# Ten dense tiles for nine, and a slot tile's VectorE work spread over six steps

## The chip, the core and the metric

The kernel runs on one core of one Trainium2 chip, as one launch. The metric is the time of one execution on the device, in microseconds (us). The engines of the core work in parallel and each runs its own list of instructions in order: TensorE (PE; its weight loads are shown as PEld), VectorE (DVE), ScalarE (ACT), GpSimd (POOL), which here issues indirect DMAs, and SyncE (SP), which issues the plain DMAs. Semaphores tie them together.

## The reference

A graph network of four layers over 4096 nodes with 128 features. The adjacency matrix `adj` (4096 x 4096, int32) holds ones with probability 0.00195, some eight in a row. Every layer normalises x, takes a ReLU, attends over the neighbours and adds the result to x.

```python
def layer0(h, adj):            # maximum over the neighbours
    return where(any(adj != 0), max over neighbours of h, 0)
def layer1(h, adj):            # attention, then two dense layers
    s = (h @ Wq) @ (h @ Wk).T - (1 - (adj > 0)) * 1e6
    M = softmax(s) @ (h @ Wv)
    return relu(relu(M @ W1 + b1) @ W2 + b2)
def layer2(h, adj):            # adj is 0 or 1, so only head 0 counts
    e = leaky_relu((h * W[0]) @ h.T + b[0], 0.2)
    return softmax(where(adj == 1, e, -9e15)) @ h
def layer3(h, adj):
    g = h @ W
    e = leaky_relu((g @ a1)[:, None] + (g @ a2)[None, :], 0.2)
    return elu(softmax(where(adj > 0, e, -9e15)) @ g)
x = x + layerN(relu(layernorm(x)), adj)     # for N = 0, 1, 2, 3
```

## The kernel before, in words

**Layer 0 and the sorting.** The kernel searches the adjacency rows for their neighbours, sorts the 4096 rows by their number of neighbours and cuts them into 32 tiles of 128 rows. Tile 0 holds the rows with the most neighbours (up to 23), tile 30 those with up to 4. Tile 31 holds rows that may have none.

**Two kinds of tile in layers 1 to 3.** A *dense tile* is computed as full attention against all 4096 columns, in 8 chunks of 512 columns. A *slot tile* gathers the rows of its neighbours: with s slots that is s indirect DMAs issued by POOL, each of one row for every partition. Before the change tiles 0 to 7 and 31 are dense (9 tiles, 72 chunks), and 23 tiles are slot tiles with 10, 10, 9, 9, 9, 9, 9, 9, 8, 8, 8, 8, 7, 7, 7, 7, 6, 6, 6, 6, 5, 5, 4 slots, 172 in all.

**Steps.** `class Plan` writes one schedule by hand, used in each of layers 1 to 3. It counts steps g, one for each dense chunk, and then some more for the last slot tiles (98 steps before). All engines loop over the same g and place their part of each tile at a fixed distance from it; nothing but this order and the semaphores says when something runs. The core of it:

- Dense chunk g: PE makes the scores in step g (`dense_scores`, L865 or L872, in layers 2 and 3 with a mask product L873). In layers 2 and 3 ACT makes the leaky part in step g (`leaky_part`, L1138). DVE adds and takes the maximum in step g+1 (`chunk_scores`, L1632). The scores have two PSUM banks, so PE's scores of chunk g+2 wait until DVE has read chunk g.
- After the eighth chunk of a tile DVE takes the row maximum (`row_maximum`, L1637), and ACT makes the exponents in two halves of 2048 columns (`exponents`, L1145). In step g PE transposes the probabilities of chunk g-11 (`transpose_probs`, L887), ACT copies them (`copy_probs`, L1153), and PE multiplies those of chunk g-12 with the values (`weigh_values`, L899). The copies have two buffers: the copy of chunk q waits until `weigh_values` of chunk q-2 is done. DVE takes the finished tile (`take`) 20 steps after the tile's first chunk.
- Slot tile k begins in step `start[k]`. POOL gathers its slots (`gather_slots`, L663) into one of three buffers, so tile k+3 waits until `weigh` of tile k is done. ACT puts its query rows into PSUM (`place_query`, L1162). DVE multiplies (`products`, L1657) and sums to scores (`scores_of`, L1667 to L1675) in step `start[k]`; ACT makes exponents (`slot_exponents`, L1170) one step later; DVE multiplies the gathered rows with them (`weigh`, L1681 and L1683) and sums (`sum_slots`, L1691) two steps after the start; `take` follows in the third. Layer 3 has no `products` and no `place_query`; its scores come from one column of the gathered rows (L1651).
- A taken tile is finished in the steps that follow (`update`, `moments`, `row_shift`, `output` on DVE, small products on PE, copies on ACT), and POOL scatters its new rows to the next layer's table (`store_row`, L631). The gathers of a layer begin when all stores of the layer before have landed.
- In layer 1 the mask of each dense tile is gathered from `adj` by POOL (`gather_mask`, L625, eleven steps before the tile's first chunk), turned into a bf16 mask by ACT (`make_mask`, L1110, four steps before), and stored for layers 2 and 3, which load it again.

In DVE's step g before the change, the order is: `take` of a dense tile, `weigh`, `chunk_scores`, `row_maximum`, `take` of a slot tile, `sum_slots`, `products` with `scores_of`, and then the finishing work.

## Time and profile before

| what | value |
|---|---|
| median of 3 runs | 1360.84 us (1360.64 to 1361.8) |
| profiled execution, its time | 1362.19 us |
| its span in the trace | 1360.4 us |
| busy share of the span: PE, DVE, ACT, POOL | 50%, 70%, 50%, 70% |
| first gather of layer 1, 2, 3 | 537.0, 826.5, 1097.3 us |
| last store of layer 1, 2, 3 | 823.4, 1094.2, 1355.9 us |

Everything before 537.0 us is layer 0, the search and the sorting. The three layers that follow share the plan, and the change is there. An engine's share of busy time is a mean over stages that differ; POOL's counts only the 0.94 to 1.0 us that each DMA instruction shows, and not the 0.3 us of issue between two of them.

### The profile page before, as it was taken

How to read it: one execution, taken by the hardware profiler on the slowest of the kernel's cores; microseconds unless marked ns; L12 is line 12 of the kernel's file. 1: busy time of each engine (PE TensorE's matmuls, PEld its weight loads, DVE VectorE, ACT ScalarE, POOL GpSimd, SP SyncE). 2: the span in 40 equal slices, each digit the busy share in tenths (PEclk: the TensorE clock that was granted, in tenths of full speed). 3: DMA queues.
4: the chain of work that ended last, by engine and by line, in shares of the span. 5: the costliest groups of instructions: out<-in, count | busy, mean ns of one | idle time of the engine just before them, and what ended most of it. 6: DMA issues, size and time to landing. Idle time of an engine off the chain costs nothing.

```text
span 1360.4 us, 14119 instructions
## 1 busy us (share of the span) xinstructions
PE 674.4 (50%) x3739; PEld 482.4 (35%) x3739; DVE 952.3 (70%) x2690; ACT 678.2 (50%) x1374; POOL 946.7 (70%) x1002
## 2 busy tenths in 40 slices
PE   0000000000000134758888765889888569989963
PEld 0000000000000022446656653566566436667653
DVE  6799869988741431767788884888787836667654
ACT  7534333341030244445766744767667447666741
POOL 1677777777676764777777656777777567777776
PEclk9999999999999999889999987899999779999985
DMA  8988877873148532645544414223233153434221
GB/s 276 336 279 269 282 239 244 282 250 111 42 135 228 114 107 53 238 146 172 177 147 135 140 39 136 84 84 115 84 84 112 42 136 86 116 84 115 53 53 46
DMA packets 101483, 199.57 MB, mean 147 GB/s; under 512 B 18260, under 2 KB 47960, under 8 KB 96792
## 3 DMA queue, kind: packets, MB, share of 16 engines
q1 hardware_dynamic: 68488, 113.26, 24.3%
q0 software_dynamic: 32912, 85.36, 23.6%
q8 instruction: 33, 0.54, 0.2%
q14 instruction: 50, 0.41, 0.1%
HBM read 172.85 MB, written 25.71 MB: 146 GB/s over the span
## 4 chain that ended last, share of the span: by engine, by line
POOL 30%; DVE 22%; issue 17%; PE 11%; DMA 9%; ACT 7%; SPq 2%; POOLq 0%; DVEq 0%; ACTq 0%
POOL adj_groups L663 15%; POOL work L602 8%; DMA work<-table,early_slots 6%; DVE rows L1389 3%; DVE work L1691 3%; PE ps_acc L899 3%; POOL work L642 3%; DVE work L1683 3%; POOL sorted_rows L612 2%; DVE score_s L1667 2%; PE ps_big L872 2%; ACT work L1145 2%; DVE work L1657 2%; POOL out_dram L631 2%; DVE work L1632 2%
## 5 line engine op out<-in xcount | busy, mean ns | idle before, releaser
L663 POOL DMA_INDIRECT adj_groups<-table,rows x516 | 489.7, 949 | 172.5 <-issue 152.1
L602 POOL DMA_INDIRECT work<-table,early_slots x256 | 244.3, 954 | 119.2 <-issue 111.5
L899 PE MATMUL ps_acc<-hs_rows,pT 128*128 128x128 f32 x1728 | 243.0, 286 | 40.9 <-ACT pT L1153 26.4
L899 PEld LDWEIGHTS ps_acc<-hs_rows,pT 128*128 128x128 f32 x1728 | 218.9, 199 | 53.8 <-ACT pT L1153 39.6
L1043 ACT ACTIVATE hT<-adj_groups,minus_half 128x4096 bf16<-128x4096 int32 x32 | 118.7, 3708 | 171.6 <-DMA adj_groups<-in_adj_dram 171.6
L1632 DVE CUSTOM_DVE_ANT_0 work<-ps_big,adj_groups 128x512 f32<-128x512 f32 x216 | 148.1, 686 | 67.2 <-ACT adj_groups L1138 46.1
L1350 DVE FIND_INDEX8 found_at<-ones,adj_groups 128x8 uint32<-128x520 int32 x256 | 176.9, 693 | 0.0
L720 PE MATMUL ps_big<-onehot_b,before_b 128*128 128x400 bf16 x2 | 0.8, 517 | 293.1 <-DVE onehot_b L1420 293.1
L1153 ACT ACTIVATE pT<-ps_big 128x512 f32<-128x512 f32 x216 | 127.7, 591 | 31.9 <-PE ps_big L887 31.6
L887 PEld LDWEIGHTS ps_big<-ident,work 128*128 128x128 f32 x864 | 111.9, 146 | 84.8 <-issue 71.8
L887 PE MATMUL ps_big<-ident,work 128*128 128x128 f32 x864 | 135.3, 281 | 0.0
L1691 DVE TENSOR_REDUCE work<-work 128x128 f32<-128x1152 f32 (+6 forms) x69 | 124.9, 1811 | 0.6
L631 POOL DMA_INDIRECT table<-h_s,rows x80 | 79.1, 989 | 63.1 <-ACT h_s L1081 32.1
L1145 ACT ACTIVATE work<-work,negmax_d 128x2048 f32<-128x2048 f32 x54 | 107.9, 1998 | 2.5 <-DVE negmax_d L1637 2.5
L720 PEld LDWEIGHTS ps_big<-onehot_b,before_b 128*128 128x128 bf16 x2 | 0.1, 104 | 293.2 <-issue 293.2
L1389 DVE TENSOR_REDUCE rows<-work 128x128 f32<-128x1024 f32 x32 | 60.8, 1904 | 45.7 <-DMA work<-table,early_slots 45.6
L872 PE MATMUL ps_big<-hT,w_a 128*128 128x512 f32 x144 | 79.2, 633 | 9.4 <-DVE chunk_max L1632 9.1
L865 PE MATMUL ps_big<-hT,chunk_a 128*128 128x512 f32 x128 | 72.0, 648 | 17.5 <-DVE chunk_max L1632 17.3
L872 PE MATMUL ps_big<-hT,chunk_a 128*128 128x512 f32 x128 | 73.2, 655 | 15.0 <-DVE chunk_max L1632 14.9
L1138 ACT ACTIVATE adj_groups<-ps_big,f_shift 128x512 f32<-128x512 f32 x72 | 49.7, 690 | 59.1 <-PE ps_big L873 58.9
L1683 DVE TENSOR_TENSOR work<-adj_groups,ps_e 128x1152 f32<-128x1152 f32 (+6 forms) x69 | 78.1, 1132 | 0.0
L642 POOL DMA_INDIRECT work<-table,rows x56 | 54.8, 979 | 22.5 <-issue 16.2
(222 smaller groups left out, 1321.1 us busy)
## 6 DMA issues: line engine op xcount, KB each, us to landing
adj_groups<-in_adj_dram SPq DMA_DIRECT2D x32, 2048.0 KB, 9.7
adj_groups<-mask SPq DMA_DIRECT2D x18, 1024.0 KB
mask<-adj_groups SPq DMA_DIRECT2D x9, 1024.0 KB, 4.4
adj_groups<-table,rows POOLq DMA_INDIRECT x516
hs_rows<-table SPq DMA_DIRECT2D x12, 512.0 KB, 6.4
work<-table,early_slots POOLq DMA_INDIRECT x256
rows<-sorted_rows SPq DMA_DIRECT2D x1, 2304.0 KB, 16.0
rows<-in_x_dram SPq DMA_DIRECT2D x4, 512.0 KB, 6.1
```

The source lines that it names most:

```text
L602: pool.indirect_dma_start(early_rows[:, b, k, :], None, tables[0], bass.IndirectOffsetOnAxis(ap=early_slots[:, b, k:k + 1], axis=0))\
L663: pool.indirect_dma_start(gathered[k % 3][:, s * width:(s + 1) * width], None, tables[layer], bass.IndirectOffsetOnAxis(ap=rows[:, t, s:s ...
L872: pe.matmul(bank, lhs, part, start=True, stop=False)
L887: mm = pe.transpose(ps_big[:, 2 + g % 2, b * P:(b + 1) * P], dense_rows[n % 2][:, j * P:(j + 1) * P], ident[:, :])
L899: mm = pe.matmul(ps_acc[:, 0:D], pT[:, g % 2, b * P:(b + 1) * P], hs[:, j, :], start=(j == 0), stop=(j == T - 1))
L1043: act.activation(square_out, adj_groups[:, t % 3, :, 0:GROUP], ACT.Square, bias=minus_half[:, :], accum_out=square_sums[:, t:t + 1]).then_ ...
L1145: act.activation(part, part, ACT.Exp, bias=negmax_d[:, n % 2, :], accum_out=denom_d[:, n % 2, half:half + 1]).then_inc(exp_ready, 1)
L1153: act.activation(pT[:, g % 2, :], ps_big[:, 2 + g % 2, :], ACT.Copy).then_inc(pT_copied2, 1)
L1350: last = dve.max_index(found_at[:, b, g * TOP:(g + 1) * TOP], ones[:, 0:TOP], adj_groups[:, t % 3, g, :])
L1632: dve.tensor_tensor_reduce(part, ps_big[:, g % 2, :], added, 1.0, -3.0e38, ALU.add, ALU.max, chunk_max[:, n % 2, c:c + 1]).then_inc(s_used, 1)
L1683: dve.tensor_tensor(w, slot_rows(k)[:, :, 0:D], probs_p[:, 0:slots].unsqueeze(2).to_broadcast([P, slots, D]), ALU.mult)\
L1691: step.mark(dve.tensor_reduce(sum_s[k % 2], w, AX.X, ALU.add))
```

## The change

One more tile, tile 8 with 10 slots, is made dense: 10 dense tiles with 80 chunks, 22 slot tiles with 162 slots, 106 steps. The plan's cost constants become 1.27 and 2.7 for 1.3 and 3.1, and slot tiles keep at least three steps from each other. By these numbers the starts of the slot tiles are 6, 11, 16, 21, 26, 31, 36, 40, 45, 49, 54, 58, 62, 66, 70, 73, 77, 80, 84, 87, 90, 93 for 6, 10, 15, 19, 24, 28, 32, 37, 41, 44, 48, 52, 56, 59, 63, 66, 70, 73, 76, 79, 81, 84, 86.

On DVE `chunk_scores` comes first in every step. A slot tile's `products` stay in step `start`, `scores_of` moves to the next, `weigh` to the third after the start, `sum_slots` to the fourth, `take` to the fifth; ACT's `slot_exponents` move to the second. The gather of tile k+3 moves with `weigh`. A dense tile's exponents are made in four quarters of 1024 columns, behind `copy_probs` of the same step, and the denominator is a sum of four. `weigh_values` trails its transposes by two steps, not one, and `take` of a dense tile comes one step later.

```diff
@@ -80,7 +80,7 @@
         self.steps = seen + count * steps
 
 
-HEAD = 8
+HEAD = 9
 
 
 LAST = 31
@@ -102,11 +102,11 @@
         self.start, issued = [], 0
         for k, t in enumerate(self.sparse):
             issued += slots[t]
-            at = int((1.3 * (issued + k * tiles / len(self.sparse)) + 3.0) / step_us) + 1
-            self.start.append(max(at, self.start[-1] + 2 if k else 0))
-
-        ready = [(self.start[k] + 3, t) for k, t in enumerate(self.sparse)]
-        ready += [(8 * n + 20, t) for n, t in enumerate(self.dense)]
+            at = int((1.27 * (issued + k * tiles / len(self.sparse)) + 3.0) / step_us) + 1
+            self.start.append(max(at, self.start[-1] + 3 if k else 0))
+
+        ready = [(self.start[k] + 5, t) for k, t in enumerate(self.sparse)]
+        ready += [(8 * n + 21, t) for n, t in enumerate(self.dense)]
         self.order, self.taken, self.finish = [], [], []
         for at, t in sorted(ready, key=lambda r: (r[0], r[1] not in self.dense, r[1])):
             first = at + at % 2
@@ -122,7 +122,7 @@
         return [k for k, at in enumerate(self.start) if at == g]
 
     def places(self, g):
-        return [k for k, at in enumerate(self.start) if g == max(at - 1, self.start[k - 1] + 2 if k else at - 1)]
+        return [k for k, at in enumerate(self.start) if g == max(at - 1, self.start[k - 1] + 3 if k else at - 1)]
 
     def takes(self, g):
         return [f for f, at in enumerate(self.taken) if at == g]
@@ -136,7 +136,7 @@
     T = N // P
     CH = N // 512
     Q = N // 1024
-    plan = Plan(T, 3.1)
+    plan = Plan(T, 2.7)
     assert T == 2 * LONGER
     x_rows = x.rearrange("(t p) d -> p t d", p=P)
     out_rows = out.rearrange("(t p) d -> p t d", p=P)
@@ -261,7 +261,7 @@
         node0 = sb("node0", [P, T], U32)
         chunk_max = sb("chunk_max", [P, 2, 8])
         negmax_d = sb("negmax_d", [P, 2, 1])
-        denom_d = sb("denom_d", [P, 2, 2])
+        denom_d = sb("denom_d", [P, 2, 4])
         f1_shift = sb("f1_shift", [P, T])
         head_shift = sb("head_shift", [P, 1])
         f1_rows = sb("f1_rows", [P, T])
@@ -678,7 +678,7 @@
                     lag = {1: 6, 2: 5, 3: 4}[layer]
                     for g in range(-6, plan.steps):
                         for k in range(NS):
-                            if g == (plan.start[k - 3] + 2 if k >= 3 else k - 6):
+                            if g == (plan.start[k - 3] + 3 if k >= 3 else k - 6):
                                 gather_slots(k)
                         if layer == 1 and g == -6:
                             gather_mask(2)
@@ -880,8 +880,8 @@
                         if g >= 2:
 
                             pe.wait_ge(pT_copied2, first + g - 1)
-                        if c % 4 == 0:
-                            pe.wait_ge(exp_ready, 2 * ND * (layer - 1) + 2 * n + c // 4 + 1)
+                        if c % 2 == 0:
+                            pe.wait_ge(exp_ready, 4 * ND * (layer - 1) + 4 * n + c // 2 + 1)
                         for b in range(4):
                             j = 4 * c + b
                             mm = pe.transpose(ps_big[:, 2 + g % 2, b * P:(b + 1) * P],
@@ -951,8 +951,8 @@
                             dense_scores(g)
                         if 0 <= g - 11 < CHUNKS:
                             transpose_probs(g - 11)
-                        if 0 <= g - 12 < CHUNKS:
-                            weigh_values(g - 12)
+                        if 0 <= g - 13 < CHUNKS:
+                            weigh_values(g - 13)
                         if layer in (1, 3):
                             for f in plan.finishes(g - 1):
                                 transpose_u(f)
@@ -1139,11 +1139,11 @@
                                        bias=head_shift[:, :] if layer == 2 else f1_shift[:, t:t + 1],
                                        scale=SLOPE - 1.0).then_inc(r_ready, 1)
 
-                    def exponents(n, half):
+                    def exponents(n, quarter):
                         act.wait_ge(nm_ready, ND * (layer - 1) + n + 1)
-                        part = dense_rows[n % 2][:, half * N // 2:(half + 1) * N // 2]
+                        part = dense_rows[n % 2][:, quarter * N // 4:(quarter + 1) * N // 4]
                         act.activation(part, part, ACT.Exp, bias=negmax_d[:, n % 2, :],
-                                       accum_out=denom_d[:, n % 2, half:half + 1]).then_inc(exp_ready, 1)
+                                       accum_out=denom_d[:, n % 2, quarter:quarter + 1]).then_inc(exp_ready, 1)
 
                     def copy_probs(g):
                         act.wait_ge(pT_ready2, first + g + 1)
@@ -1205,15 +1205,15 @@
                             leaky_part(g)
                         if g + 2 < 8:
                             copy_group(g + 2)
-                        n, c = divmod(g - 9, 8)
-                        if 0 <= n < ND and c < 2:
-                            exponents(n, c)
                         if 0 <= g - 11 < CHUNKS:
                             copy_probs(g - 11)
+                        n, c = divmod(g - 9, 8)
+                        if 0 <= n < ND and c in (0, 1, 3, 5):
+                            exponents(n, (c + 1) // 2)
                         if layer < 3:
                             for k in plan.places(g):
                                 place_query(k)
-                        for k in plan.begins(g - 1):
+                        for k in plan.begins(g - 2):
                             slot_exponents(k)
                         if layer in (1, 3):
                             for f in plan.finishes(g - 1):
@@ -1696,7 +1696,7 @@
                         if t in plan.dense:
                             n = plan.dense.index(t)
                             dve.wait_ge(pv_done2, first + 8 * (n + 1))
-                            step(dve.tensor_tensor(small[:, 2:3], denom_d[:, n % 2, 0:1], denom_d[:, n % 2, 1:2], ALU.add))
+                            step(dve.tensor_reduce(small[:, 2:3], denom_d[:, n % 2, :], AX.X, ALU.add))
                             step(dve.reciprocal(small[:, 3:4], small[:, 2:3]))
                             total, scale = ps_acc, small[:, 3:4]
                         else:
@@ -1736,23 +1736,24 @@
                         dve.tensor_tensor(q_rows[:, t, :], h_s[:, f % 4, 0:D], w0_rows[:, :], ALU.mult).then_inc(q_made, 1)
 
                     for g in range(0, plan.steps):
-                        for f in plan.takes(g):
-                            if plan.order[f] in plan.dense:
-                                take(f)
-                        for k in plan.begins(g - 2):
-                            weigh(k)
                         if 0 <= g - 1 < CHUNKS:
                             chunk_scores(g - 1)
                         if g >= 8 and g % 8 == 0 and g // 8 <= ND:
                             row_maximum(g // 8 - 1)
                         for f in plan.takes(g):
+                            if plan.order[f] in plan.dense:
+                                take(f)
+                        for k in plan.begins(g - 1):
+                            scores_of(k)
+                        for k in plan.begins(g - 3):
+                            weigh(k)
+                        for f in plan.takes(g):
                             if plan.order[f] not in plan.dense:
                                 take(f)
-                        for k in plan.begins(g - 2):
+                        for k in plan.begins(g - 4):
                             sum_slots(k)
                         for k in plan.begins(g):
                             products(k)
-                            scores_of(k)
                         if layer == 1:
                             for f in plan.finishes(g - 4):
                                 dve.wait_ge(dve_step, step.n)
```

## Rows read from the trace of the kernel before

**Rows 1.** Busy time by stretch: us, each engine busy (x instructions), clock, DMA

```profile
561.10:770.70 209.60, 166.55 (x989) 121.95 (x990) 168.27 (x407) 133.73 (x266) 153.06 (x161) 0.95 0.44 145
850.00:1045.90 195.90, 171.88 (x1000) 121.86 (x999) 160.47 (x369) 137.58 (x339) 147.40 (x155) 0.96 0.31 86
1120.10:1301.90 181.80, 168.56 (x998) 119.29 (x999) 125.80 (x336) 119.61 (x235) 137.92 (x145) 0.98 0.35 91
```

**Rows 2.** Line L1637 by layer: duration min/median/max ns, first and last start us

```profile
L1637 DVE TENSOR_REDUCE negmax_d<-chunk_max x9: 161/161/164, 561.1 to 770.7; 128x1 f32<-128x8 f32 x9
...
L1637 DVE TENSOR_REDUCE negmax_d<-chunk_max x9: 161/161/163, 850.0 to 1045.9; 128x1 f32<-128x8 f32 x9
...
L1637 DVE TENSOR_REDUCE negmax_d<-chunk_max x9: 161/161/162, 1120.1 to 1301.9; 128x1 f32<-128x8 f32 x9
```

**Rows 3.** TensorE in order of time, one step of layer 2: start, us, what

```profile
939.50 1.02 PE L872 MATMUL ps_big<-hT,chunk_a 128*128 128x512 f32 x2
940.36 0.38 PE L873 MATMUL ps_big<-adj_groups,ident_b 128*128 128x512 bf16 x1
940.58 0.60 PE L887 MATMUL ps_big<-ident,work 128*128 128x128 f32 x4
941.01 1.06 PE L899 MATMUL ps_acc<-hs_rows,pT 128*128 128x128 f32 x8
941.91 1.02 PE L872 MATMUL ps_big<-hT,chunk_a 128*128 128x512 f32 x2
```

**Rows 4.** VectorE groups in 850:1045.9: count | busy us, mean ns | idle before

```profile
L1691 DVE TENSOR_REDUCE work<-work 128x128 f32<-128x1152 f32 (+3 forms) x16 | 32.2, 2012 | 0.0
...
L1667 DVE TENSOR_REDUCE score_s<-work 128x9 f32<-128x1152 f32 (+4 forms) x16 | 19.8, 1237 | 0.6
...
L1657 DVE TENSOR_TENSOR work<-adj_groups,ps_e 128x1152 f32<-128x1152 f32 (+4 forms) x16 | 19.8, 1236 | 3.3 <-ACT ps_e L1162 3.2
...
L1683 DVE TENSOR_TENSOR work<-adj_groups,ps_e 128x1152 f32<-128x1152 f32 (+4 forms) x16 | 19.5, 1218 | 0.0
```

**Rows 5.** Waits, stretches 850.0:1045.9 and (second row) 1120.1:1301.9: us, times, longest

```profile
DVE rdenom_s L1681 <- ACT ps_e L1170: 19.7, 9, 3.3
...
DVE rdenom_s L1681 <- ACT ps_e L1170: 33.8, 14, 5.2
...
PE ps_big L872 <- DVE chunk_max L1632: 11.7, 10, 4.0
...
PE ps_acc L899 <- ACT pT L1153: 8.6, 12, 1.2
```

**Rows 6.** Waits between GpSimd and VectorE, 561.1:770.7, then 1120.1:1301.9

```profile
POOL adj_groups L663 <- DVE work L1683: 9.9, 7, 1.8
...
DVE score_s L1651 <- DMA adj_groups<-table,rows: 7.6, 4, 4.4
```

**Rows 7.** Line L663, the gathers, by layer: duration min/median/max, first and last start

```profile
L663 POOL DMA_INDIRECT adj_groups<-table,rows x172: 940/944/1056, 537.0 to 799.5; - x172
...
L663 POOL DMA_INDIRECT adj_groups<-table,rows x172: 940/944/1001, 826.5 to 1074.0; - x172
...
L663 POOL DMA_INDIRECT adj_groups<-table,rows x172: 940/944/1002, 1097.3 to 1344.2; - x172
```

**Rows 8.** Line L631, the stores, by layer: the same columns

```profile
L631 POOL DMA_INDIRECT table<-h_s,rows x32: 967/987/1031, 598.3 to 823.4; - x32
...
L631 POOL DMA_INDIRECT table<-h_s,rows x32: 967/998/1004, 885.2 to 1094.2; - x32
...
L631 POOL DMA_INDIRECT out_dram<-h_s,node x32: 963/1001/1012, 1156.1 to 1355.9; - x32
```

**Rows 9.** GpSimd, then ScalarE, in order of time: mask of dense tile 3

```profile
597.10 0.94 POOL L625 DMA_INDIRECT adj_groups<-in_adj_dram,node  x1 [0.30 <-issue]
...
605.18 3.62 ACT L1110 ACTIVATE adj_groups<-adj_groups 128x4096 bf16<-128x4096 int32 x1 [11.59 <-DMA adj_groups<-in_adj_dram,node]
```

**Rows 10.** The page's costliest groups: the exponents of dense tiles

```profile
L1145 ACT ACTIVATE work<-work,negmax_d 128x2048 f32<-128x2048 f32 x54 | 107.9, 1998 | 2.5 <-DVE negmax_d L1637 2.5
```

## The prediction

> **What bounds the kernel now.** I read the schedule first and then, for each of the three layers that share it, three views: when the gathers and stores of POOL begin and end, how fast the dense tiles follow each other, and who waits for whom.
>
> POOL first. One gather shows 0.944 us [rows 7] and the next begins 0.30 us behind it [rows 9], so a gather costs 1.245 us and a store 1.29 us. Layers 2 and 3 each have 172 gathers and 32 stores, which is 214.1 + 41.3 = 255 us. Layer 3 runs from 1097.3 us [rows 7] to its last store at 1355.9 us [rows 8], 258.6 us: it is POOL's from end to end. Layer 2 takes 267.7 us by the same two rows, layer 1 286.4 us (with seven mask gathers its POOL work is 264 us). So layers 1 and 2 have a second limit.
>
> The row maximum stands at the end of every eighth chunk, so first and last of them are 64 steps apart [rows 2]. A step takes 209.6/64 = 3.28 us in layer 1, 195.9/64 = 3.06 in layer 2 and 181.8/64 = 2.84 in layer 3. In layer 1 one stall of 11.59 us is in it, where ACT waits for the mask of dense tile 3 to land [rows 9]; without it a step is 3.09 us. Against that stands the work in these stretches [rows 1]: PE 2.60, 2.69 and 2.63 us a step, DVE 2.63, 2.51 and 1.97, ACT 2.09, 2.15 and 1.87. No engine's work fills the step. In layer 1 POOL waits for buffers that DVE has not freed, 9.9 us, and in layer 3 DVE waits for gathers, 7.6 us [rows 6]. So in layer 1 the chain PE, ACT, DVE sets the pace, in layer 3 POOL does, and layer 2 is near balance.
>
> Why the chain is slower than its engines: a slot tile comes to DVE in two lumps, products and scores together (1.24 + 1.24 us and small pieces) and, two steps on, weigh and sum (1.22 + 2.01 us) [rows 4], and the weigh stands ahead of the chunk. It waits there for exponents that ACT makes behind a dense tile's 2 us exponents [rows 10]: 19.7 us in layer 2, 33.8 us in layer 3 [rows 5]. PE has two score banks, so a late chunk stops it: 11.7 us in layer 2, and 8.6 us more because the copy of the probabilities comes behind the same exponents [rows 5].
>
> **The change part by part.**
>
> *One slot tile less.* Ten gathers fewer in each layer, 12.4 us of POOL. In layer 1 a mask gather more takes 1.2 us back. POOL's work falls to 253 us in layer 1 and 243 us in layers 2 and 3; with the 4 us that layer 3 now spends beside POOL's work, a layer cannot fall under about 256, 246 and 246 us.
>
> *Eight steps more.* Each costs a full step: 72 steps now lie between first and last row maximum, for 64. At today's pace that is 25, 24 and 23 us. This is the price, and only a faster step pays it; 0.1 us a step is worth 7.2 us a layer, 21.6 us in all.
>
> *The spreading.* Products, scores, weigh and sum fall into four different steps behind the chunk, so a chunk waits for one piece of at most 2.0 us and not for two. Where starts lie four steps apart, sum and next products still meet (3.2 us). The tiles also come less often, 17 in 72 steps for 16 in 64; the four groups of rows 4 are 91.3/64 = 1.43 us a step, so DVE loses 0.08 us a step. Weigh waits less: its exponents stand behind at most one quarter, and the chunk fills 0.6 us of the wait. Cost above nothing: where two starts lie three steps apart (five times), `place_query` falls into the same step as the products, and these wait for ACT, up to a step, 2.7 us; below, nothing, if DVE runs late anyway. I take half, inside the step below.
>
> *Quarters.* Four instructions for two. If a quarter takes half of a half's 1.998 us [rows 10] nothing is added. From above: 4096 columns take 3.62 us [rows 9] and 2048 take 1.998; the line through both leaves 0.37 us a piece, 0.75 us a tile. ACT has 2.15 us of work in the step [rows 1], so I cost it at nothing; were ACT full it would be 7.5 us a layer. The Trainium skill, "VectorE: DVE Perf Modes", in its section on the TRN2 errata, says that VectorE and ScalarE instructions with operands in SBUF pay a fixed cost each, so that splitting one costs time. The line through the two rows agrees with that in kind; by the rule the sum would stay as it is, or grow by 22 us where ACT is full.
>
> *`weigh_values` one step later.* PE no longer waits for a copy just made: 8.6 us in layer 2 [rows 5], 0.13 us a step. Against it, the copy of chunk q waits for the product of chunk q-2, which now stands in the same PE step behind q's transposes: their ends lie 941.18 and 942.07 us apart [rows 3], 0.89 us. ACT has that idle time today, and once it trails PE by so much the wait is gone. I take nothing; the bound is the first rival.
>
> *`take` of a dense tile behind the chunk.* DVE's wait for the product goes, PE's for the emptied accumulator comes; both are a few us a layer in today's trace, and I count them as even.
>
> *The mask stall.* Ahead of the mask of tile 3 POOL has 38 instructions for 48 since 537.0 us: the gather starts 12.5 us earlier, near 584.5 us, and lands about 592.6. ACT comes to it near 561.1 + 12 x 2.7 = 593.5 us, so this wait vanishes. The mask of tile 5 has 78 POOL instructions ahead of it, 634.5 us, lands near 642.5, and ACT is there at 637: I leave 5 us.
>
> *The step after.* In a step that nothing stops, PE's scores follow each other 2.41 us apart [rows 3]; with the finishing work and the slow-clock pieces (granted clock 0.95 to 0.98 on the mean: stretches at 2.4 GHz with short ones at 1.2) it is busy 2.60 to 2.69 us [rows 1]. The step lies between that and today's 3.09, 3.06 and 2.84. As each wait named above shrinks and DVE's load is now below PE's, I go near the lower end: 2.68, 2.70 and 2.65 us.
>
> *The tail.* From the last row maximum to the last store take 52.7, 48.3 and 54.0 us [rows 2, 8], in 24 steps before and after. Behind the last chunk begin five slot tiles, not six; one of some 5.5 slots costs DVE 5.7 us (rows 4, for 8 slots) x 5.5/8 = 4 us. So 48.7 and 44.3 us in layers 1 and 2. In layer 3 the tail is POOL's now; POOL's floor would leave 32 us, layer 2's tail 44; I take 41.
>
> The head of each layer (first gather to first row maximum, 24.1, 23.5 and 22.8 us) is unchanged. The sum:
>
> Layer 1: 24.1 + 72 x 2.68 + 5 + 48.7 = 270.8, 15.6 less.
> Layer 2: 23.5 + 72 x 2.70 + 44.3 = 262.2, 5.5 less.
> Layer 3: 22.8 + 72 x 2.65 + 41 = 254.6, 4.0 less.
>
> Together 25.1 us off the profiled 1362.19 us: 1337.1. The median lies 1.35 us below that execution: 1336 us.
>
> **The rivals.**
>
> *ACT becomes the bound (slower).* If each copy waits the full 0.89 us, ACT's steps are 2.98, 3.04 and 2.76 us, and the layers 287.4, 286.7 and 262.5: 24 us more, 1385 us. For it: in layers 2 and 3 the next chunk needs ACT's leaky part first. Against it: ACT may run a step behind PE before anything waits, and 0.89 us of lag suffices to end the wait. It decides from the point where ACT's own work without idle time passes PE's step. Chance 0.08.
>
> *The step does not fall (the change does not do what it says).* At 3.09, 3.06 and 2.84 us the sum is 39 us more: 1400 us. For it: chains through four engines stay, with `place_query` late. Against: the waits that it removes are 0.3 to 0.5 us a step. Chance 0.05.
>
> *Half of it.* Midway (2.88, 2.88, 2.75) the layers come to 6 us more, 1367 us. Chance 0.16; a step of 2.75 to 2.8 throughout gives 1345 to 1358, chance 0.14.
>
> *POOL sets everything.* If the chain runs at its engines' work, the layers are 256, 246 and 246 us: 65 us less, 1296 us. Against it: layer 1's DVE and PE would need 2.5 us a step. Chance 0.05; 1298 to 1318, chance 0.08.
>
> *A busier DVE slows POOL.* With DVE busy 80% of a stretch [rows 1] the longest gather took 1.056 us, the median 0.944 [rows 7]: 0.11 us at the most. If each of 162 took that, a layer's POOL time would grow by 18 us, the floors to 275, 264 and 264, and the time would be 1352 us. Chance 0.03. [...]
>
> **How the numbers follow.** The forecast, 1318 to 1345 us, has a chance of 0.41; all of 1298 to 1358 has 0.66. A measurement tells about 0.2% from no change, 1358.1 to 1363.6 us. Faster than that: 0.41 + 0.08 + 0.05 + 0.14 + 0.03 = 0.71, and a part of the halfway case, 0.03, makes 0.74. Same: 0.05 of that case. Slower: the rest of it, 0.08, and the two rivals above it, together 0.21. The range of 8 in 10 is 1305 to 1375: it leaves 0.07 below and 0.13 above.
>
> **What would show it.** Right: row maxima some 21.5 us apart per tile in all three layers; ACT's 11.6 us wait for a mask gone; PE's waits for chunks and copies under 8 us a layer; POOL waiting for DVE in layer 2. Wrong: a step near 2.9 us with ACT waiting for PE at `copy_probs` (the first rival), DVE waiting for `place_query`, or gathers over 1.0 us. If layer 3 is no shorter though POOL does less, the eight steps ate it.

## The result, and the profile after

The changed kernel takes 1353.51 us (median of 5 runs, 1352.28 to 1354.28), the kernel before beside it 1360.84 (5 runs, 1357.69 to 1361.8): ratio 0.9934, 95% interval 0.992 to 0.9948. It is faster by 7.3 us, where 25 were forecast; 1353.51 lies in the range, and outside the likeliest case's own 1318 to 1345. The profiled execution has a span of 1352.4 us.

Line L1637 (the row maximum) of the changed kernel by layer, the same columns as [rows 2]:

```profile
L1637 DVE TENSOR_REDUCE negmax_d<-chunk_max x10: 160/161/163, 560.4 to 789.3; 128x1 f32<-128x8 f32 x10
...
L1637 DVE TENSOR_REDUCE negmax_d<-chunk_max x10: 160/161/163, 862.9 to 1052.4; 128x1 f32<-128x8 f32 x10
...
L1637 DVE TENSOR_REDUCE negmax_d<-chunk_max x10: 161/161/163, 1121.0 to 1303.3; 128x1 f32<-128x8 f32 x10
```

Nine tiles of eight steps now lie between first and last: 228.9, 189.5 and 182.3 us over 72 steps, 3.18, 2.63 and 2.53 us a step where [rows 2] had 3.28, 3.06 and 2.84. In layers 2 and 3 the step fell by 0.43 and 0.31 us; in layer 1 by 0.10.

The gathers and then the stores of the changed kernel by layer, the columns of [rows 7, 8]:

```profile
L663 POOL DMA_INDIRECT adj_groups<-table,rows x162: 940/945/1056, 537.0 to 813.2; - x162
...
L663 POOL DMA_INDIRECT adj_groups<-table,rows x162: 940/945/1057, 841.2 to 1074.5; - x162
...
L663 POOL DMA_INDIRECT adj_groups<-table,rows x162: 940/946/985, 1100.7 to 1335.2; - x162
...
L631 POOL DMA_INDIRECT table<-h_s,rows x32: 968/990/1092, 597.1 to 836.7; - x32
...
L631 POOL DMA_INDIRECT table<-h_s,rows x32: 968/1002/1004, 898.7 to 1097.6; - x32
...
L631 POOL DMA_INDIRECT out_dram<-h_s,node x32: 967/1002/1004, 1158.2 to 1348.5; - x32
```

From first gather to last store (in us; head and tail are what lies before the first and behind the last row maximum):

| layer | before | forecast | after | head, 72 steps, tail of after |
|---|---|---|---|---|
| 1 | 286.4 | 270.8 | 299.7 | 23.4, 228.9, 47.4 |
| 2 | 267.7 | 262.2 | 256.4 | 21.7, 189.5, 45.2 |
| 3 | 258.6 | 254.6 | 247.9 | 20.4, 182.3, 45.2 |

Layers 2 and 3 gained 22.0 us together, 12.5 more than forecast. Layer 1 lost 13.3 where 15.6 were to be gained. The whole miss is in layer 1.

Busy time of the changed kernel between first and last row maximum, a row a layer (the columns of [rows 1]):

```profile
560.40:789.30 228.90, 188.59 (x1085) 139.83 (x1086) 172.33 (x426) 148.55 (x313) 151.29 (x159) 0.93 0.44 146
862.50:1052.40 189.90, 182.21 (x1100) 130.99 (x1100) 163.22 (x391) 153.65 (x391) 144.19 (x151) 0.99 0.33 96
1121.20:1303.30 182.10, 177.62 (x1104) 129.58 (x1103) 130.30 (x355) 138.42 (x292) 138.12 (x145) 1.00 0.36 99
```

In layers 2 and 3 TensorE is busy 96% and 98% of the stretch. In layer 1 no engine is over 83%: 40 us in which TensorE stands still, at a granted clock of 0.93. Waits of the changed kernel in layer 1's stretch, 560.4 to 789.3 (us, times, longest):

```profile
ACT pT L1153 <- PE ps_acc L899: 51.7, 40, 3.8
...
POOL adj_groups L663 <- DVE work L1683: 26.2, 10, 5.8
DVE sum_d L1716 <- PE ps_f L929: 21.1, 9, 7.4
...
DVE shift_s L1596 <- ACT rstd_s L1073: 13.6, 7, 2.8
...
PE ps_f L929 <- ACT hid_s L1179: 12.1, 3, 7.1
...
PE ps_t L908 <- issue: 11.0, 4, 3.5
...
ACT adj_groups L1110 <- DMA adj_groups<-in_adj_dram,node: 5.4, 2, 4.1
```

Three of these point at ScalarE's finishing work: VectorE's shift waits for the deviation, TensorE's second product for the hidden layer's activation, TensorE's transpose at L908 for something that the view calls "issue". The same three in the kernel before, in the same window:

```profile
PE ps_f L929 <- ACT hid_s L1179: 13.5, 2, 12.4
...
PE ps_t L908 <- issue: 4.4, 3, 1.7
...
DVE shift_s L1596 <- ACT rstd_s L1073: 0.7, 3, 0.3
```

12.4 us of the first are one stop behind the late mask of [rows 9]. Apart from it, four waits of 1.1 to 1.7 us stood behind a conversion before. Now there are seven, one behind each conversion from step 28 on: 7.1 us (4.1 of them a late mask), 1.3, and five of 2.4 to 3.5. One such place, in order of time (start, us, engine, line, what; idle before it in brackets):

```profile
748.25 3.60 ACT L1110 ACTIVATE adj_groups<-adj_groups 128x4096 bf16<-128x4096 int32 x1
...
748.38 1.13 PE L899 MATMUL ps_acc<-hs_rows,pT 128*128 128x128 f32 x8 [0.24 <-DVE u_s L1710]
...
751.75 0.28 ACT L1071 ACTIVATE log_s<-mv_s,eps_col 128x1 f32<-128x1 f32 x1
752.07 0.20 ACT L1073 ACTIVATE rstd_s<-log_s 128x1 f32<-128x1 f32 x1
752.17 0.35 ACT L1189 ACTIVATE chunk_a<-ps_t,head_cols 128x128 f32<-128x128 f32 x1
752.30 0.16 DVE L1596 SCALAR_TENSOR_TENSOR shift_s<-mv_s,rstd_s 128x1 f32<-128x1 f32 x1 [2.78 <-ACT rstd_s L1073]
752.42 0.69 DVE L1632 CUSTOM_DVE_ANT_0 work<-ps_big,adj_groups 128x512 f32<-128x512 f32 x1
...
752.62 0.30 PE L908 MATMUL ps_t<-ident,u_s 128*128 128x128 f32 x1 [3.12 <-issue]
752.76 1.08 PE L865 MATMUL ps_big<-hT,queries 128*128 128x512 f32 x2
...
754.49 1.91 PE L899 MATMUL ps_acc<-hs_rows,pT 128*128 128x128 f32 x8
```

ScalarE's mask conversion (`make_mask`, 3.60 us) stands in its step ahead of the deviation (L1071, L1073) and of a dense row's copy (`copy_row`, L1189). VectorE's shift starts when the deviation is there, and its chunk behind that. TensorE's `transpose_u` writes the bank that `copy_row` empties, so it starts at 752.62, behind L1189, and the next scores (L865) stand behind it in TensorE's order. Eight matmuls behind the stop take 1.91 us, the same eight ahead of it 1.13; from 753.6 to 757.0 the granted clock is 0.50, the level of 1.2 GHz.

The plan makes this meeting. The conversion is in step 8n - 4. In the new plan seven slot tiles end in steps 16, 24, 32, 48, 56, 64 and 72, whose deviation is four steps later, and dense tiles in steps 22, 30 and so on to 70, whose `copy_row` is six steps later: seven of each, all in the conversion's steps, and three activations of the hidden layer with them. Read in the same way, the old plan puts five deviations, four row copies and three activations there, so such meetings are not new; there are more of them.

### The profile page after: what moved, and what is told of

Its sections match the earlier page's. It is cut to its first block, busy times and chain, and to the rows that moved or that the text cites. A ratio compares the mean times of both kernels' runs of the same rounds, so it can differ in the third digit from the quotient of the medians.

```text
span 1352.4 us, 15117 instructions
## 1 busy us (share of the span) xinstructions
PE 715.4 (53%) x4092; PEld 519.9 (38%) x4092; DVE 946.5 (70%) x2725; ACT 730.4 (54%) x1540; POOL 922.0 (68%) x973
## 3 DMA queue, kind: packets, MB, share of 16 engines
q0 software_dynamic: 32096, 85.49, 23.2%
## 4 chain that ended last, share of the span: by engine, by line
POOL 26%; PE 21%; DVE 18%; issue 15%; DMA 9%; ACT 7%; SPq 2%; POOLq 0%; DVEq 0%; ACTq 0%
POOL adj_groups L663 11%; POOL work L602 8%; PE ps_acc L899 6%; DMA work<-table,early_slots 5%; PE ps_big L872 4%; DVE rows L1389 3%; DVE work L1691 3%; PE ps_big L887 3%; POOL work L642 3%; POOL sorted_rows L612 2%; PE ps_big L865 2%; ACT work L1145 2%; POOL out_dram L631 2%; DVE work L1632 2%; DVE work L1683 2%
## 5 line engine op out<-in xcount | busy, mean ns | idle before, releaser
L663 POOL DMA_INDIRECT adj_groups<-table,rows x486 | 461.9, 950 | 185.7 <-issue 146.4
L899 PE MATMUL ps_acc<-hs_rows,pT 128*128 128x128 f32 x1920 | 262.4, 281 | 15.3 <-DVE u_s L1710 12.1
L899 PEld LDWEIGHTS ps_acc<-hs_rows,pT 128*128 128x128 f32 x1920 | 241.0, 197 | 18.8 <-issue 18.7
L1632 DVE CUSTOM_DVE_ANT_0 work<-ps_big,adj_groups 128x512 f32<-128x512 f32 x240 | 164.6, 687 | 94.9 <-ACT adj_groups L1138 72.7
L1153 ACT ACTIVATE pT<-ps_big 128x512 f32<-128x512 f32 x240 | 143.0, 596 | 125.0 <-PE ps_acc L899 119.1
L887 PEld LDWEIGHTS ps_big<-ident,work 128*128 128x128 f32 x960 | 122.6, 144 | 97.2 <-ACT pT L1153 45.6
L887 PE MATMUL ps_big<-ident,work 128*128 128x128 f32 x960 | 148.3, 278 | 0.0
L1145 ACT ACTIVATE work<-work,negmax_d 128x1024 f32<-128x1024 f32 x120 | 137.0, 1142 | 0.4 <-DVE negmax_d L1637 0.4
L631 POOL DMA_INDIRECT table<-h_s,rows x80 | 79.3, 991 | 67.4 <-ACT h_s L1081 34.6
L1691 DVE TENSOR_REDUCE work<-work 128x128 f32<-128x1152 f32 (+5 forms) x66 | 117.9, 1786 | 0.1
L865 PE MATMUL ps_big<-hT,chunk_a 128*128 128x512 f32 x128 | 73.3, 660 | 7.8 <-DVE chunk_max L1632 7.8
L1683 DVE TENSOR_TENSOR work<-adj_groups,ps_e 128x1152 f32<-128x1152 f32 (+5 forms) x66 | 73.7, 1116 | 0.0
```

What stands on the lines that cost most here:

```text
L631: pool.indirect_dma_start(dst, bass.IndirectOffsetOnAxis(ap=node, axis=0), h_s[:, f % 4, 0:columns], None).then_inc(scattered[f % 4], 16)
L663: pool.indirect_dma_start(gathered[k % 3][:, s * width:(s + 1) * width], None, tables[layer], bass.IndirectOffsetOnAxis(ap=rows[:, t, s:s ...
L887: mm = pe.transpose(ps_big[:, 2 + g % 2, b * P:(b + 1) * P], dense_rows[n % 2][:, j * P:(j + 1) * P], ident[:, :])
L899: mm = pe.matmul(ps_acc[:, 0:D], pT[:, g % 2, b * P:(b + 1) * P], hs[:, j, :], start=(j == 0), stop=(j == T - 1))
L1145: act.activation(part, part, ACT.Exp, bias=negmax_d[:, n % 2, :], accum_out=denom_d[:, n % 2, quarter:quarter + 1]).then_inc(exp_ready, 1)
L1153: act.activation(pT[:, g % 2, :], ps_big[:, 2 + g % 2, :], ACT.Copy).then_inc(pT_copied2, 1)
```

## Experiments

The kernel before, run beside each, took 1361.4 to 1362.8 us. Ratios are to it, with 95% intervals. "Step" is the mean over a layer's steps between first and last row maximum.

**1. The conversion's place** (e1_mask_last).

```
-if layer == 1: if (g + 4) % 8 == 0 and ...: make_mask(...)    # ahead of hidden_relu, deviation, copy_row
+the same two lines as the last of ScalarE's step
```

> The changed kernel with one edit: in layer 1 ACT converts a dense tile's mask (3.6 us) at the end of its step, behind the finishing work, and not ahead of it. Theory 1 (the conversion stands ahead of the finishing work of a tile that ends in the same step, so DVE's row_shift and PE's transposes wait for it, 13.6 us and 11 us in layer 1): the wait of DVE's shift for rstd falls under 4 us, the 228.9 us between the first and last row maximum of layer 1 fall by 12 to 25 us, layers 2 and 3 keep their time, and the whole takes 1328 to 1342 us. Theory 2 (ACT is held because each copy waits for the product in the same PE step, 51.7 us in layer 1): no change beyond 3 us, 1350 to 1357 us. Theory 3 (the mask lands too late, one stall near 615 us): the stall and the time stay, 1350 to 1357 us.

1331.79 us, 0.9773 (0.9757 to 0.9789). Layer 1 takes 278.5 us (21.2 less) at 2.87 us a step. Its waits in 560.4 to 789.3, and the busy times between its first and last row maximum (the columns of [rows 1]):

```profile
DVE shift_s L1596 <- ACT rstd_s L1073: 1.1, 1, 1.1
...
PE ps_f L929 <- ACT hid_s L1179: 0.7, 1, 0.7
...
561.00:767.80 206.80, 177.64 (x1086) 132.13 (x1087) 171.22 (x426) 147.62 (x313) 150.44 (x158) 0.98 0.48 161
```

TensorE's wait at L908 is gone. Of the 22 us by which the stretch is shorter, TensorE's idle time is only half (40.3 to 29.2 us); the other half is its busy time, 188.6 to 177.6 us for the same work, at a granted clock of 0.98 for 0.93. Two lines in another place are worth three times the whole change.

**2. The same move in the kernel before** (e6_before_mask_last).

> The kernel before with the mask conversion at the end of ACT's step and nothing else. Theory 1 says that before the change the conversion was hidden, since DVE trailed ACT and waited only 0.7 us for the finishing work behind it: layer 1 stays within 5 us of 286.4 us and the whole takes 1355 to 1364 us. Its rival, that the old place cost as much before as after: layer 1 falls by 12 to 20 us, the whole to 1341 to 1350 us.

1374.09 us, 1.0103 (1.0084 to 1.0121), slower than both readings; in the profiled execution, at 1367.53 us the fastest of six, layer 1 is 9 us longer. TensorE's waits for the hidden layer are gone there too, but it waits 23.2 us for the copies of the probabilities (562.0 to 778.8) where it waited 4.5, 10.1 of them behind a mask that landed late. The old place was not bad in itself: with the old plan it was the better one, and the same move gains 21 us of layer 1 under the new plan. Which part of the new plan turns it round, no run shows; it is not the values' later step alone, since with that set back (e7, below) layer 1 still takes 281.9 us.

**3. Which wait counts** (e11_shift_ahead, e13_row_ahead). One moves only deviation and normalised row ahead of the conversion, the other only `hidden_relu` and `copy_row`.

```
 e11: +deviation(f of step g - 4), normalised(f of g - 5)   ahead of make_mask, layer 1
 e13: +hidden_relu(f of g - 2), copy_row(dense f of g - 6)  ahead of make_mask, layer 1
```

> The changed kernel with only the reciprocal deviation and the normalised row moved ahead of the mask conversion in layer 1; the row's copy to the other layout and the hidden layer's activation stay behind it. It takes away VectorE's 13.6 us of waits for the deviation and keeps TensorE's 11.0 and 12.1 us of waits for the row's copy and the hidden layer. If VectorE's wait is what costs layer 1 its time, most of the 22 us come back: 1335 to 1340. If it is TensorE's, little does: 1347 or more.

> The counterpart to the run with the deviation ahead: here only the hidden layer's activation and the copy of a dense tile's row are moved ahead of the mask conversion in layer 1; the deviation and the normalised row stay behind it. VectorE keeps its 13.6 us of waits for the deviation, TensorE's 11.0 and 12.1 us go. If TensorE's wait behind the conversion is what costs layer 1 its 21 us, the run comes to 1333 to 1340 us. If each of the two waits is enough to hold the layer, so that only both together help, it stays at 1348 or more.

e11: 1358.22 us, 0.9968 (0.9958 to 0.9979). e13: 1333.33 us, 0.9796 (0.9778 to 0.9814). Waits in 560.4 to 789.3, first of e11 (its lines stand four lower):

```profile
PE ps_f L929 <- ACT hid_s L1179: 17.4, 8, 7.0
...
PE ps_t L908 <- issue: 11.9, 4, 3.5
...
DVE shift_s L1600 <- ACT rstd_s L1073: 1.5, 2, 1.0
```

and of e13 (three lower):

```profile
DVE shift_s L1599 <- ACT rstd_s L1073: 21.6, 8, 6.4
...
PE ps_f L929 <- ACT hid_s L1179: 0.3, 1, 0.3
```

In e11 VectorE's wait is gone, TensorE's two are 29.3 us for 23.1, and layer 1 takes 307.8 us, 8.1 more. In e13 VectorE waits longer than ever, 21.6 us, TensorE for neither (0.3 us), and layer 1 takes 281.2 us, 18.5 less. So VectorE's wait costs next to nothing and TensorE's two are the price. That L908's "issue" is the wait for `copy_row` is shown with it: the row is gone from e13, and of what `transpose_u` waits for that copy alone has moved.

**4. Meeting or length** (e14_mask_later). The order inside the step stays that of the change; the conversion goes to step 8n - 1.

```
-if (g + 4) % 8 == 0 and ...: make_mask((g + 4) // 8)
+if (g + 1) % 8 == 0 and ...: make_mask((g + 1) // 8)      # its gather three steps later too
```

> The changed kernel with the mask conversion in its old place inside ScalarE's step, ahead of the finishing work, but three steps later (step 8n - 1 for 8n - 4, the mask's gather three steps later with it). By the plan no dense row's copy, no deviation and no hidden layer's activation fall into these steps, only three normalised rows. If the meeting with the finishing work in the same step is the cause, the run comes to 1330 to 1340 us although the order inside the step is that of the change. If 3.6 us ahead of anything in a step cost it wherever they stand, or if the chunk now waits for its mask, it stays at 1348 or more.

1335.8 us, 0.9816 (0.9798 to 0.9834), layer 1 283.8 us. 3.6 us ahead of other work in a step cost little where nothing in that step is waited for. The layer is 5.3 us longer than in e1, and TensorE waits for the hidden layer again (560.4 to 789.3):

```profile
PE ps_f L929 <- ACT hid_s L1179: 17.0, 9, 5.2
```

Of these, 9.8 us are two stops behind masks that landed late, 4.5 and 4.4 us. Which of TensorE's two waits was the dearer one in the changed kernel stays open: no run took one away alone.

**5. What the conversion still costs** (e5_mask_halves, e9_mask_eighth), both on top of e1.

```
 e5: +two activations of 2048 columns in steps 8n - 4 and 8n - 3 for one of 4096
 e9: -act.activation(masks[n % 2], landing, ...)
     +act.activation(masks[n % 2][:, 0:512], landing[:, 0:512], ...)
```

> The changed kernel with the mask conversion at the end of ACT's step (as in the run with that edit, 1331.8 us) and cut into two halves of 1.8 us in two following steps. If what is left of layer 1's longer step (2.87 us against 2.62 in layer 2) comes from the 3.6 us piece on ACT: the steps of layer 1 fall to 2.70 to 2.80 us, the whole to 1320 to 1327 us. If it comes from DVE's own work and its waits for PE in the finishing chain: no change beyond 2 us, 1329 to 1334 us.

> The mask at the end of ScalarE's step, and only the first 512 of the 4096 columns of each dense tile's mask converted, so seven eighths of every mask conversion are left out and the attention masks are incomplete. It takes about 3 us of ScalarE out of each of layer 1's mask steps and tells what is left of that layer's excess over layers 2 and 3 (2.87 us a step where they have 2.62 and 2.53). If the conversion still costs its time there, layer 1's step falls to about 2.65 and the layer from 278.5 to about 262 us, the run to about 1316. If the rest is layer 1's own (gathers, other work of the step), the step stays near 2.8, the layer at 273 or more and the run at 1326 or more.

Halves: 1329.13 us, 0.9754 (0.9737 to 0.977), 2.7 us under e1, but layer 1 takes 278.0 us at 2.86 us a step, 0.5 less: the length of the piece is not what is left, and the second reading holds. An eighth: 1319.86 us, 0.969 (0.9674 to 0.9706); layer 1 takes 268.8 us at 2.72 us a step, between the two expectations. So at the end of the step the conversion still costs layer 1 9.7 us, and the rest, 0.1 to 0.2 us a step over layers 2 and 3, is layer 1's own. TensorE shows where they go: in e1 its L923 waits 8.4 us, five times, for a copy of ScalarE (`copy_u`) that stands in the step behind a conversion; in the run with an eighth it waits 1.2 us.

**6. The parts of the change** (e2_spread_only: the changed kernel with `HEAD = 8`, nine dense tiles; e3_tile_only: the kernel before with `HEAD = 9`; e12_nine_mask_last: e1 with `HEAD = 8`).

> The changed kernel with nine dense tiles again (23 slot tiles, 172 slots, 72 chunks, 110 steps by the new plan): the spreading, the quarters and the later product alone. If the spreading is what shortens layers 2 and 3 and they are then POOL's: layer 3 stays near 259 us because POOL has 255 us of work, layer 2 falls from 267.7 to 258 to 262 us, layer 1 (286.4) lies between 275 and 290 us, and the whole takes 1340 to 1356 us. If the tenth dense tile is what shortens them: layer 2 stays at 268 us or above and the whole takes 1360 us or more.

> The kernel before with ten dense tiles, and nothing else of the change (its order, halves and plan constants: 22 slot tiles, 162 slots, 80 chunks, 100 steps). By the prediction's own sum the eight steps then cost the old pace, 3.09, 3.06 and 2.84 us, and only POOL gains: layer 1 about 295 us, layer 2 about 288, layer 3 about 268, the whole about 1385 to 1400 us. If the step was POOL's in layers 2 and 3 all along, it falls by itself with ten gathers less: layer 3 about 250 us, layer 2 about 262, the whole 1340 to 1355 us.

> The mask at the end of ScalarE's step and nine dense tiles where the change has ten: what the tenth tile is worth once the mask is out of the way. If GpSimd's gathers set the layers, as they do with nine tiles in layers 2 and 3 (262.3 and 259.7 us), layer 1 falls only to some 275 and the run to about 1345. If TensorE and VectorE set them, one tile fewer is 8 steps of 2.6 us fewer a layer, and the run comes below 1320.

Spread alone: 1365.67 us, 1.0021 (1.0011 to 1.0031). Tile alone: 1366.03 us, 1.0027 (1.0013 to 1.004). Spreading alone lowers the steps to 3.14, 2.62 and 2.53 us, but 172 gathers a layer remain, and what the steps give up the tails take. Layer 3 of e2, its last row maximum and last store:

```profile
L1637 DVE TENSOR_REDUCE negmax_d<-chunk_max x9: 160/161/163, 1121.9 to 1283.9; 128x1 f32<-128x8 f32 x9
...
L631 POOL DMA_INDIRECT out_dram<-h_s,node x32: 967/1001/1010, 1159.9 to 1360.8; - x32
```

76.9 us of tail, where there were 54.0. Layers 2 and 3 of e2 come out at 262.3 and 259.7 us, as its first reading had them; layer 1, with the conversion in its old place, takes 296.2, and the whole misses that reading. The tile alone does the reverse: tails of 34.0, 28.3 and 27.9 us, paid for with eight more steps at 3.23, 3.03 and 2.85; the shorter tails were in neither of its readings, and 1366 lies between them. Each part moves the bound to the other; with the conversion in its old place only both together gain. With the conversion out of the way nine tiles take 1353.38 us, 0.9937 (0.9921 to 0.9954), so there the spreading gains a little by itself (8.8 us), and the tenth tile is worth another 21.6 us. Layer 1 took 282.7 us, not 275.

**7. The values one step later** (e4_values_early, on the changed kernel; e7_values_take_early, on e1).

```
 both: -if 0 <= g - 13 < CHUNKS: weigh_values(g - 13)
       +if 0 <= g - 12 < CHUNKS: weigh_values(g - 12)
 e7:   -ready += [(8 * n + 21, t) ...]    +ready += [(8 * n + 20, t) ...]
```

> The changed kernel with weigh_values one step behind its transposes, as before the change: a copy of the probabilities no longer waits for the product two chunks back in the same PE step. Theory 2 (that wait, 51.7 us of ACT's time in layer 1 and 23 to 30 us in layers 2 and 3, is what holds the step): layer 1 falls by 15 us or more, the whole to 1330 to 1342 us. Theory 1 (it is idle time that ACT has anyway, and the mask conversion holds layer 1): layer 1 within 4 us of 299.7 us; layers 2 and 3 the same or some us longer, because PE waits for copies just made again; the whole 1350 to 1364 us.

> The changed kernel with the mask conversion at the end of ACT's step, and with weigh_values one step behind its transposes and the take of a dense tile after 20 steps, both as before the change. The run with weigh_values alone set back lost 27 us, 36 us of them waits of PE for an accumulator that the later take had not emptied. If the later product is worth nothing by itself (ACT's waits for it are idle time anyway): 1328 to 1336 us, the layers within 3 us of 278.5, 254.6 and 247.7. If it spares PE waits for copies just made: PE waits for them 5 us or more in layer 2, layers 2 and 3 grow by 4 to 12 us each, the whole takes 1340 to 1355 us.

e4: 1380.3 us, 1.0126 (1.0109 to 1.0143). TensorE waits for VectorE to empty the accumulator (in 560 to 790):

```profile
PE ps_acc L899 <- DVE u_s L1710: 25.8, 8, 4.3
```

The take stands a step too late for the values, so half of a pair was set back, and neither theory could be read from it. e7 sets back both: 1329.95 us, 0.9765 (0.9748 to 0.9781), 1.8 us under e1. In e1 ScalarE waits 91.4 us for the product of the same step (560 to 1280); in e7 that is gone, TensorE waits 18.9 us for the copy in its place, and the time is the same within 0.2%. It is the sum of two things: layer 1 is 3.4 us longer (281.9), with 15.0 us of these waits, and layer 2 is 4.7 us shorter (249.9).

**8. Quarters or halves** (e8_exp_halves: e1 with the exponents in halves again, in chunks 0 and 1).

> The changed kernel with the mask conversion at the end of ACT's step, and a dense tile's exponents in two halves of 2 us again, behind the copy. The prediction costed the quarters at nothing on ACT and gave them a part in the shorter wait of DVE's weigh: if so, that wait rises from some 10 us to 15 or 20 us a layer and the time to 1335 to 1345 us. If the quarters' extra 0.9 us a tile on ACT (5.3 us against 4.4) is what counts: 1322 to 1329 us. If neither: 1330 to 1334 us.

1339.25 us, 0.9833 (0.9816 to 0.9849), 7.5 us over e1: layer 2 grows by 9.9 us, layer 1 shrinks by 2.9. The rows for the exponents in the changed kernel, to be read against [rows 10]:

```profile
L1145 ACT ACTIVATE work<-work,negmax_d 128x1024 f32<-128x1024 f32 x120 | 137.0, 1142 | 0.4 <-DVE negmax_d L1637 0.4
...
L1145 ACT ACTIVATION_READ_ACCUMULATOR work<-work,negmax_d 128x1 f32 x120 | 23.2, 193 | 0.0
```

Four times 1142 ns are 0.57 us a tile more than twice 1998. Every piece is followed by a read of its sum (193 ns; 196 in the kernel before), and two more of these make it 0.95 us. The quarters cost that and still gain, but not by the wait that the expectation named: VectorE's wait for a slot tile's exponents is 11.5 us in layer 2 with halves and 10.6 in e1. What grows there with halves are TensorE's waits in the finishing work, for a normalised row and its copy (12.0 us for 1.9), and GpSimd's for VectorE (9.7 us for none).

**9. Together** (e10_combined: e5 and e7; e15_halves_apart: e10 with the halves in steps 8n - 3 and 8n - 1 and the mask's gather three steps later).

> The mask converted in two halves at the end of ScalarE's step, together with the weighted values two steps earlier and the dense tile's take moved with them. With the mask as the one cause, the other two edits are worth 1.8 and 2.7 us and the run comes to 1325 to 1330. If the wait of ScalarE for the product of the same step hides behind the conversion's lump, taking both away gives more than the sum, below 1322.

> The fastest version so far (mask in two halves, weighted values and take earlier; 1325.0 us) with the two halves at the ends of steps 8n - 3 and 8n - 1, the steps without a quarter of the exponents, and the mask's gather three steps later. If the 10 us that the conversion still costs layer 1 come from where it meets other work of ScalarE, the layer falls from 278.5 to 270 or less and the run to 1317 or less. If it is ScalarE's sum of work, nothing moves: 1323 to 1327.

e10: 1325.0 us, 0.9729 (0.9713 to 0.9745), the fastest version: 28.5 us under the changed kernel by the medians. e15: 1338.86 us, 0.9839 (0.982 to 0.9858), slower than both expectations, for a reason that neither had. ScalarE in order of time:

```profile
603.45 1.91 ACT L1111 ACTIVATE adj_groups<-adj_groups 128x2048 bf16<-128x2048 int32 x1 [10.78 <-DMA adj_groups<-in_adj_dram,node]
```

The gather moved by three steps and the first half by only one, so ScalarE waits 23.8 us for masks to land in 560 to 767 (e10: 8.7). It says nothing of the question it was put to; whether a better place brings the 9.7 us back stays open.

## Why the prediction was wrong, point by point

**The step that failed is "the step after", in layer 1:** 2.68 us forecast, 3.18 measured, 36 us in 72 steps, of which 5 us stood in the sum as the mask's wait; head and tail were right within 2 us. It went by the engines' sums of work (TensorE 2.60, VectorE 2.63, ScalarE 2.09) and by the waits that stood in the trace. TensorE's busy time came out as it had it, 188.6/72 = 2.62; its idle time, for which 2.68 leaves 0.08 us a step, was 40.3/72 = 0.56. It took the mask conversion as a part of ScalarE's sum and as a wait for its landing, never as 3.6 us that stand at one place in ScalarE's order. Which instructions the new plan puts behind it could have been read from the plan: `finish` modulo 8, plus four and six. That count says where to look, not the price, since the old plan has such meetings too. Experiments 1, 3 and 4 show this as the cause of 16 to 21 us; with seven eighths of the conversion away the step is 2.72, near the forecast.

**The steps of layers 2 and 3 were right in kind and sized too high:** 2.70 and 2.65 forecast, 2.63 and 2.53 measured. The forecast set them at TensorE's busy time of the kernel before, which held pieces at the slow clock. With these waits shorter (VectorE for a slot tile's exponents 10.6 and 14.2 us for 19.7 and 33.8 [rows 5]; TensorE for chunks 3.9 and 2.3) the granted clock rose to 0.99 and 1.00 from 0.96 and 0.98 [rows 1], and TensorE's busy time fell to 182.2/72 = 2.53 and 177.6/72 = 2.47 us a step. The shorter heads give 1.8 and 2.4 us more, which was not foreseen. But in layer 3 the step no longer sets the length, and in layer 2 hardly. GpSimd's waits in their stretches (863 to 1052.4, then 1121.2 to 1303.3):

```profile
POOL adj_groups L663 <- issue: 39.9, 131, 0.3
POOL table L631 <- issue: 6.1, 20, 0.3
...
POOL adj_groups L663 <- issue: 38.1, 125, 0.3
POOL out_dram L631 <- issue: 5.5, 18, 0.3
POOL out_dram L631 <- DVE h_s L1730: 0.3, 1, 0.3
POOL adj_groups L663 <- DVE work L1683: 0.3, 1, 0.3
```

From a layer's first to its last gather, 233.3 and 234.5 us, GpSimd stops for others 0.3 and 0.6 us in all. Layers 2 and 3 are 11.3 and 10.7 us shorter than before, near the 12.4 us of ten gathers. And in e8 layer 3 takes 247.6 us, as in e1 (247.7), although its 72 steps take 188.5 us for 182.2: the tail gives it back (38.6 us for 45.1). So GpSimd sets the length of layer 3, and a step of 2.62 us costs it no more than one of 2.53. Layer 2 is at the edge: in e8 GpSimd does stop there (13.0 us, for VectorE), and the layer grows by 9.9.

**The mask stall** went as forecast: the 11.59 us for tile 3 [rows 9] are gone, 5.4 us are left where 5 were. The layer stopped elsewhere all the same.

**The tails:** 47.4, 45.2 and 45.2 us for 48.7, 44.3 and 41. Only layer 3's was off, and there the end is GpSimd's.

**Quarters:** 0.95 us a tile with the reads of the sums, which the forecast's line through two rows did not have, and so above its bound of 0.75; costed at nothing, they gain 7.5 us with the conversion moved. The Trainium skill, "VectorE: DVE Perf Modes", in its section on the TRN2 errata, lets one expect a cost from the split, and there is one, 0.29 us for each piece more and 0.19 for its read; the time went the other way, since others waited behind the longer piece (experiment 8).

**The values later and the take** were costed at nothing, and experiment 7 agrees within 1.8 us in sum.

**The rivals.** *ACT becomes the bound:* its sign, ScalarE waiting for the product at `copy_probs`, is there in all layers, 51.7 us in layer 1 alone, and setting both back gains 1.8 us in sum, 4.7 in layer 2 (experiment 7). *The step does not fall* holds for layer 1 alone, for a reason that it did not name. *Half of it:* by its own steps the layers come to 4 us more than before, or 9 with the mask's wait, not 6. *Steps of 2.75 to 2.8 throughout, 1345 to 1358 us:* the time fell there, but no layer has that step. *POOL sets everything:* right for layer 3 (247.9 us against its 246) and in part for layer 2, where GpSimd gathers without a stop but 23 us follow behind the last gather (256.4 against 246); wrong for layer 1, 299.7 against 256. *A busier DVE slows POOL:* VectorE is busy 86% of layer 2's stretch, and a gather still has a median of 0.945 us and a longest of 1.057. The Trainium skill, "SBUF — State Buffer", in its section on who interferes with whom, says that a reduce on this chip never contends with GpSimd, and that an instruction with at most one operand from SBUF, outside the modes that use two ports, does not either. These rows agree: the reduces, and the products and `weigh`, whose second operand lies in PSUM, held no gather for their length.

**The signs.** Maxima 21.5 us apart per tile: 25.4, 21.1 and 20.3. Waits of TensorE under 8 us a layer: yes in layers 2 and 3; in layer 1 9.5 us for chunks. GpSimd waiting for VectorE: not in layer 2 but in layer 1 (26.2 us), and there 8.7 in e1, without TensorE's stops.

## What to carry to other kernels

When a schedule with fixed offsets is re-planned, list for each long instruction what the new plan puts behind it in the same step and which engine waits for that; a sum of work per engine does not see it. Of the waits that a long instruction causes, price first those of the engine that the stretch is bound by: the others may grow, as VectorE's did, while the time falls. Check also whether a part that never waits already sets the length, as GpSimd does in layer 3: there a slower step cost nothing. Two parts that each gain nothing alone can still gain together when each shifts the bound to what the other relieves.

## What was not expected of the hardware

A wait can stand under "issue": TensorE's 11.0 us ahead of L908 were a wait for ScalarE's copy, as the run without it shows. And a stop of TensorE cost more than its own length: the eight matmuls behind a stop of 3.12 us took 1.91 us where they took 1.13 ahead of it, with the granted clock at 0.50 from 753.6 to 757.0, and layer 1's stretch had a granted clock of 0.93 with these stops and 0.98 without (e1, e13), between the levels of 1.2 and 2.4 GHz. Half of what e1 gains in this stretch is TensorE's shorter busy time (experiment 1).
